# Graph attention on eight cores: another split of the weighing among four engines, and other fills between gathers

### What is the reference?

```python
h = relu(layernorm(x))                       # x: 8192 x 256, h projected: 8 heads x 32
h = (h @ W.T).reshape(n, 8, 32)
attn = s_src[:, None, :] + s_dst[None, :, :] + adj[:, :, None] * We[:, 0] + be
attn = where(adj > 0, attn, -inf)            # about 33 neighbours in a row of 8192
attn = softmax(leaky_relu(attn, 0.2), axis=1)
out = x + einsum('ijh,jhd->ihd', attn, h).reshape(n, 256) + relu(layernorm(x)) @ Wr.T + br
```

### Which lines change?

GpSimd weighs 16 slots of tiles 0 to 4 (12 of tile 5, 4 of tile 6, none of tile 7), where it weighed 20 of tiles 0 to 5. VectorE still weighs 20 slots of tiles 0 to 5 and 36 of tile 6; ACT weighs 4 of tiles 0 to 4 and 8 of tile 5. The fill grows from 224 to 320 elements, and 8 new fills stand between the gathers of tile 7. In tile 6 VectorE adds the second half of a group of weighed slots to the first (`fold`), so that TensorE adds up half of them.

```diff
-SHARE = 20
-SHARE_LATE = 4
-OWN = STRIDE - SHARE
-POOLED = 20
+OWN = 20
+POOLED = 16
+POOLED_LATE = (12, 4, 0)
 LENT = 8
-ENDS = 3
+ENDS = 2
...
-        idle = sb("idle", [P, 224])
+        idle = sb("idle", [P, 320])
...
         def own(t):
-            return STRIDE - (SHARE_LATE if t == T - 2 else SHARE)
-        def scaled(t):
-            return STRIDE if t >= T - 2 else OTHERS
+            return STRIDE - POOLED_LATE[1] if t == T - 2 else OWN
+        def pooled(t):
+            return POOLED if t < T - 3 else POOLED_LATE[t - T + 3]
+        def others(t):
+            return STRIDE - pooled(t)
...
                     if t == 0 or t == 1 and s < STRIDE - LENT:
                         space(STRIDE * t + s)
+                    if t == T - 1 and 2 * pooled(T - 3) - LENT <= s < STRIDE - LENT and s % 2 == 1:
+                        space(2 * STRIDE - LENT + (s - 2 * pooled(T - 3) + LENT) // 2)
                     j = s - STRIDE + LENT
-                    if 0 < t < T - 1 and j >= 0 and due(j):
+                    if t > 0 and j >= 0 and due(j):
                         if j * POOLED < STRIDE:
                             pool.wait_ge(d_ok, 2 * t - 1)
-                        weigh_pooled(t - 1, OTHERS + j * POOLED // STRIDE)
+                        weigh_pooled(t - 1, others(t - 1) + j * POOLED // STRIDE)
                     j = s + LENT
-                    if t > 1 and j < STRIDE and due(j):
-                        weigh_pooled(t - 2, OTHERS + j * POOLED // STRIDE)
+                    if t > 1 and j < STRIDE and due(j) and j * POOLED // STRIDE < pooled(t - 2):
+                        weigh_pooled(t - 2, others(t - 2) + j * POOLED // STRIDE)
+            for n in range(LENT * POOLED // STRIDE, pooled(T - 2)):
+                weigh_pooled(T - 2, others(T - 2) + n)
...
-                weigh_shared(t, own(t), scaled(t), a_ok)
+                weigh_shared(t, own(t), others(t), a_ok)
...
-                add(t, slots[:, at + LEAD:at + GS, :]).then_inc(sum_ok, 1)
+                add(t, slots[:, at + LEAD:at + (half(LEAD, GS) if t == T - 2 else GS), :]).then_inc(sum_ok, 1)
                 pe.wait_ge(w_ok, 3 * t + 2)
-                add(t, slots[:, at + GS:at + own(t), :]).then_inc(sum_ok, 1)
+                add(t, slots[:, at + GS:at + (half(GS, own(t)) if t == T - 2 else own(t)), :]).then_inc(sum_ok, 1)
...
+            def fold(t, s0, s1, done):
+                at, n = row(t, s0), half(s0, s1) - s0
+                V.tensor_tensor(slots[:, at:at + n, :], slots[:, at:at + n, :], slots[:, at + n:at + 2 * n, :],
+                                ALU.add).then_inc(done, 1)
...
-                for s0, s1, done in ((0, LEAD, lead_ok), (LEAD, GS, w_ok), (GS, own(t), w_ok)):
-                    weigh_slots(t, s0, s1, done)
+                if t < T - 2:
+                    for s0, s1, done in ((0, LEAD, lead_ok), (LEAD, GS, w_ok), (GS, own(t), w_ok)):
+                        weigh_slots(t, s0, s1, done)
+                else:
+                    weigh_slots(t, 0, LEAD, lead_ok)
+                    v.wait_ge(d_ok, 2 * t + 1)
+                    for n, (s0, s1) in enumerate(((LEAD, GS), (GS, own(t)))):
+                        weigh_slots(t, s0, s1, late_ok)
+                        v.wait_ge(late_ok, n + 1)
+                        fold(t, s0, s1, w_ok)
```

More of the change, by code:

```diff
@@ L36 @@
 HOISTED = 2
-SHARE = 20
-SHARE_LATE = 4
-OWN = STRIDE - SHARE
-POOLED = 20
+OWN = 20
+POOLED = 16
+POOLED_LATE = (12, 4, 0)
 LENT = 8
-ENDS = 3
-OTHERS = STRIDE - POOLED
-ACT_SUM = 4 if OTHERS > OWN else 3
-NG = ACT_SUM + POOLED // 4
+ENDS = 2
+NG = 8
 FIRST = 36
@@ L228, in own, with half, summed @@
         def own(t):
-            return STRIDE - (SHARE_LATE if t == T - 2 else SHARE)
-        def scaled(t):
-            return STRIDE if t >= T - 2 else OTHERS
-        def shared_before(t):
-            return sum(scaled(i) - own(i) for i in range(t)) // STEP
+            return STRIDE - POOLED_LATE[1] if t == T - 2 else OWN
[3 more added lines that the diff above has]
+            return STRIDE - pooled(t)
+        def shared_before(t):
+            return sum(others(i) - own(i) for i in range(t)) // STEP
+        def half(s0, s1):
+            return (s0 + s1) // 2
+        def summed(t, s):
+            if s < GS:
+                return 1
+            if s < own(t):
+                return 2
+            after = (others(t) - s - 1) // STEP if s < others(t) else (STRIDE - s - 1) // STEP
+            if s < others(t):
+                return 4
+            return NG if after == 0 else 3 + (others(t) > own(t)) + pooled(t) // STEP - after
         def x_at(n):
@@ L303, in build @@
         filled = sem("filled")
+        late_ok = sem("late_ok")
         sum_ok = sem("sum_ok")
@@ L446, in wait_free @@
             def wait_free(t, s):
[L448 to L453, removed]
+                if s == 0 or summed(t, s) > summed(t, s - 1):
+                    pool.wait_ge(sum_ok, NG * t + summed(t, s))
             def due(j):
@@ L770, in sums @@
                     add(t, lap_slots[:, 0:SHORT - STRIDE, :]).then_inc(sum_ok, 1)
-                for s in range(own(t), scaled(t), STEP):
+                for s in range(own(t), others(t), STEP):
                     pe.wait_ge(a_ok, shared_before(t) + (s - own(t)) // STEP + 1)
[L773 to L777, removed]
+                    last = add(t, slots[:, at + s:at + s + STEP, :])
+                if others(t) > own(t):
+                    last.then_inc(sum_ok, 1)
+                for s in range(others(t), STRIDE, STEP):
+                    if s == others(t) + ENDS * STEP and t + 3 < T:
                         turn_end(t + 3)
-                    pe.wait_ge(g_ok, POOLED * t + s - OTHERS + STEP)
-                    add(t, slots[:, at + s:at + s + STEP, :], stop=(s + STEP == STRIDE)).then_inc(sum_ok, 1)
+                    pe.wait_ge(g_ok, sum(pooled(i) for i in range(t)) + s - others(t) + STEP)
+                    add(t, slots[:, at + s:at + s + STEP, :], stop=(s + STEP == STRIDE)).then_inc(
+                        sum_ok, summed(t, s) - (summed(t, s - STEP) if s > others(t) else 3 + (others(t) > own(t))))
             def sums_in_parts():
```

### What does the profiler show before the change?

How to read it: one execution, slowest core, us unless ns; L and a number is a source line. 1 busy time by engine, 2 the same in 40 slices (tenths; PEclk the granted TensorE clock), 3 DMA queues, 4 the chain that set the end, 5 groups by cost and what they waited for, 6 DMA issues and landing times.

```text
span 687.2 us, 5911 instructions; the slowest of 8 cores (629.6 to 687.2 us)
## 1 busy us (share of the span) xinstructions
PE 354.0 (52%) x1380; PEld 275.5 (40%) x1380; DVE 454.2 (66%) x1577; ACT 130.2 (19%) x313; POOL 471.0 (69%) x614
## 2 busy tenths in 40 slices
PE   4978998100000066248344832944484284259695
PEld 3856885100000055126234721832372173138474
DVE  5577989444236998399766988796898830629043
ACT  1423541120000020002006004200200240314521
POOL 2523416888873058887888888888888888886620
PEclk9989999755555579569856955875695577559799
DMA  7599748673331613336533843753333333333210
GB/s 253 157 319 335 270 160 313 197 268 90 102 87 47 245 49 87 87 92 236 178 95 92 335 94 88 263 172 87 95 89 90 89 94 89 91 92 106 84 56 12
DMA packets 28418, 99.37 MB, mean 145 GB/s; under 512 B 7249, under 2 KB 10962, under 8 KB 27602
## 3 DMA queue, kind: packets, MB, share of 16 engines
q0 software_dynamic: 16512, 46.52, 24.6%
q1 hardware_dynamic: 11282, 52.31, 21.2%
q10 hardware_dynamic: 576, 0.00, 0.0%
HBM read 88.98 MB, written 9.83 MB: 144 GB/s over the span
## 4 chain that ended last, share of the span: by engine, by line
POOL 42%; DVE 19%; issue 16%; PE 14%; DMA 5%; another core or an unknown queue 1%; DVEq 1%; ACT 1%; ACTq 0%; SPq 0%
POOL gath L443 31%; POOL gath L462 10%; PE p_h L746 9%; DVE top_v L899 6%; DVE top_j L905 4%; PE p_h L712 4%; DMA gath<-in_x_dram 3%; DMA h_rows<-gath 2%; DVE key_hi L960 1%; PE p_tr L700 1%; DVE stats L852 1%; DVE key_lo L960 1%; DVE list_hi L955 1%; DVE list_lo L955 1%
## 5 line engine op out<-in xcount | busy, mean ns | idle before, releaser
L443 POOL DMA_INDIRECT gath<-h_rows,idx x344 | 334.7, 973 | 94.0 <-issue 72.1
L746 PE MATMUL p_h<-gath,ident 128*128 128x264 f32 x876 | 248.6, 449 | 207.0 <-POOL gath L462 103.5
L746 PEld LDWEIGHTS p_h<-gath,ident 128*128 128x128 f32 x876 | 191.6, 223 | 260.4 <-POOL gath L462 110.7
L905 DVE FIND_INDEX8 top_j<-top_v,adj_t 128x8 uint32<-128x256 f32 x256 | 101.9, 421 | 15.7 <-issue 15.7
L462 POOL TENSOR_TENSOR gath<-gath 128x256 f32<-128x256 f32 x120 | 77.8, 648 | 37.6 <-ACT gath L610 35.4
L899 DVE MAX8 top_v<-adj_t 128x8 f32<-128x256 f32 x256 | 86.4, 409 | 16.6 <-issue 12.5
L1056 DVE TENSOR_TENSOR gath<-gath,p_tr 128x1024 f32<-128x1024 f32 (+4 forms) x33 | 86.6, 2668 | 5.2 <-ACT p_tr L609 4.7
L609 ACT ACTIVATE p_tr<-z 128x512 f32<-128x512 f32 x7 | 4.2, 601 | 392.6 <-DVE z L1045 344.2
L434 POOL TENSOR_SCALAR gath<-gath,rstd,nmr 128x256 f32<-128x256 f32 x64 | 35.3, 562 | 53.7 <-PE p_tr L700 34.7
L712 PE MATMUL p_h<-gath 128*128 128x264 f32 (+1 forms) x256 | 67.9, 412 | 7.7 <-ACT gath L558 7.7
L712 PEld LDWEIGHTS p_h<-gath 128*128 128x128 f32 x256 | 49.2, 202 | 16.2 <-ACT gath L558 8.5
(11 more groups left out here) (141 smaller groups left out, 322.8 us busy)
## 6 DMA issues: line engine op xcount, KB each, us to landing
adj_t<-in_adj_dram SPq DMA_DIRECT2D x6, 4096.0 KB
h_rows<-gath SPq DMA_DIRECT2D x16, 528.0 KB, 3.7
adj_t<-in_adj_dram SPq DMA_DIRECT2D x16, 512.0 KB, 15.8
gath<-in_x_dram SPq DMA_DIRECT2D x3, 2048.0 KB, 15.5
gath<-h_rows,idx POOLq DMA_INDIRECT x344
gath<-in_x_dram SPq DMA_DIRECT2D x2, 512.0 KB, 8.7
gath<-in_x_dram SPq DMA_DIRECT2D x1, 1024.0 KB, 12.5
out_dram<-o_buf SPq DMA_DIRECT2D x8, 128.0 KB
```

The lines of the kernel that those rows point to most:

```text
L443: pool.indirect_dma_start(slots[:, row(t, s), :], None, h_rows[:, :], bass.IndirectOffsetOnAxis(ap=idx[:, t % 2, s:s + 1], axis=0)).then_i ...
L746: last = mm(p_a[t % 2], ident[:, :], rows[:, s, :], start=(first and s == 0), stop=(stop and s == n - 1))
L905: last = V.max_index(top_j[:, TOP * n:TOP * n + TOP], top_v[:, TOP * n:TOP * n + TOP], adj_t[:, t % 2, n * SEG:(n + 1) * SEG])
```

### How long did it take before?

| | |
|---|---|
| times of three runs | 749.34, 689.22, 691.54 us (median 691.54) |
| profiled execution | 688.75 us, span of its slowest core, core 5: 687.2 us |
| spans of cores 0, 1, 2, 3 | 629.6, 630.3, 637.7, 636.0 us |
| spans of cores 4, 5, 6, 7 | 630.3, 687.2, 635.0, 672.0 us |
| busy on core 5 | GpSimd 471.0 us (69%), VectorE 454.2 (66%), TensorE 354.0 (52%), ACT 130.2 (19%) |
| VectorE busy on core 5, 150 to 210 us | 22.14 of 60 us, 75 instructions |
| VectorE busy on core 0, 149 to 210 us | 47.10 of 61 us, 177 instructions |
| ended last, core 5 | GpSimd 42%, VectorE 19%, issue 16%, TensorE 14% |

### Faster or slower?

The edit saved 5.5% of the run time.

Against the kernel before, on the same chip, the changed kernel took 0.945 of the time (95% interval 0.939 to 0.951): executions of 646 to 654 us where the kernel before took 683 to 692 us. The other six of its ten executions took 659 to 712 us, five of them over 690, with the cores of one die slower than the rest, and the ratio leaves such executions of both kernels out. Over all ten the medians are 689.8 us before and 675.0 us after. The kernel before took 665 to 704 us there, median 674.5.

A forecast was written before the change was run, and what follows sets the result against it. Core 5 was taken as the bound, by VectorE until 246 us, GpSimd to about 613, then TensorE; 15.6 us less, 4.8 back and 8 less at the end made about 19, a 668 span; forecast 667 us, range 630 to 686.

The forecast's parts named there:

- The likeliest case is that the gaps mostly stay: Tiles 0 and 1, core 5: VectorE's unexplained idle gaps mostly remain despite longer fills; the kernel takes 667 us.
- The case named beside it: Longer fills end VectorE's gaps; core 5 loses about 43 us of delay against core 0, pays 9.3 us: 635 us.
- the 19 us of the forecast: Total gain predicted on core 5 from fewer GpSimd weighings, new fills and a shorter end, to a span of 668 us.
- faster: The predicted outcome that the changed kernel is faster by over 2%, given a chance of 0.77.
- GpSimd loses 24 of 120 weighings, 15.6 us: Second stage, 246 to about 613 us, limited by GpSimd: 24 weighings of 0.65 us go, all on core 5's chain.
- the forecast of this stage: Second stage of core 5: 15.6 us less for weighings, 4.8 us given back by eight new fills in tile 7.
- 8 us less at the end, by the backlog of TensorE: End of core 5: tile 5 ready about ten gathers sooner, 16 products spared, TensorE's backlog goes; about 8 us less.
- The longer fills cost 72 x 0.13 = 9.3 us where there is no wait: Tiles 0 and 1: GpSimd pays 9.3 us; core 5's wait covers it, on other cores it eats the gain.
- over 40: Time in us that cores other than core 5 were said to have in hand against the cost of longer fills.
- The other side: ACT's 32 added instructions a tile, or a shifted beat, bring gaps to a further stage: 692 us; slower by over 2% 0.05.

### Why was the prediction partly right?

The main cause of the gain is that the longer fills in the first two tiles keep VectorE out of its gaps (idle time between instructions for which the profile shows nothing that it waited for), and with that the rest of the change begins to pay. On the late core of the second chip, core 3, VectorE was busy for 17.34 of the 60 us from 150 to 210 us with the short fill, and GpSimd waited 27.8 us for the first weights; with the long fill it was busy for 51.53 us and the wait was gone. With the long fill alone the whole kernel fell from 674.5 to 659.4 us. With all the rest of the change and the short fill it took 674.2 us, and with both it took 639.0 us, in one execution. In the trace of the kernel before on the first chip it is core 5 that is late, in the same way: VectorE busy for 22.14 of these 60 us, a wait of 33.35 us, and 687.2 us in all, where core 0 took 629.6.

- *"The likeliest case is that the gaps mostly stay", 667 us.* This step failed. In the first two tiles the gaps went as long as there were fills, and the kernel took 646 to 654 us on the first chip and 639 us on the second. The case named beside it, that the fills end the gaps and the time is about 635 us, is what happened, 4 us below the second chip and over 10 below the first. The step also had the wrong price: where the gaps did stay, with the short fill, the rest of the change gained nothing (674.2 us against 674.5), not the 19 us of the forecast. So it is in part luck that "faster" was right and that the time lay within the range. That VectorE's idle time had no releaser and stood beside dense gathers was a sign that the gathers' spacing governs it, and it deserved more weight than the chance it got. The median over every execution on the first chip, 675.0 us, was near 667 for another reason: five of the ten took 691 to 712 us. In the trace of the changed kernel that took 704 us there, GpSimd of core 5 waited 6.6 us for the first weights and 19.5 us for weights at 304 us, so the longer fill does not rule such waits out.
- *GpSimd loses 24 of 120 weighings, 15.6 us.* Right. From the first gather of tile 2 to that of tile 7, GpSimd of core 5 took 308.0 us before and 295.5 us with the new split and the short fill: 12.5 us for 20 weighings, 0.63 us each. The group of weighings fell from 77.8 to 60.1 us. With the eight new fills at 4.8 us the forecast of this stage was 10.8 us, and core 5 of the second chip, which has no gaps and makes the most gathers, 344, took 635.7 us with the short fill against 646.4: 10.7 us.
- *8 us less at the end, by the backlog of TensorE.* Mis-sized, and different by core. On core 5 it was 21.4 us from the last gather to TensorE's last sum before, and 21.6 us after: TensorE now waits 19.77 us for the last rows, and landing, scores and weighing take the time that the backlog took. TensorE of core 5 also lost 7.0 us in eight gaps after 600 us before, and none after, which the forecast did not see. Cores with fewer gathers at the end did gain. With the long fill in both kernels, the time from the last gather to the end of the span fell from 42.9 us (657.8 - 614.9) to 27.3 us (635.3 - 608.0) on core 3 and from 35.4 to 25.4 us on core 7.
- *The longer fills cost 72 x 0.13 = 9.3 us where there is no wait.* Mis-sized: a fill grew by 0.082 us (300 to 382 ns), 72 x 0.082 = 5.9 us, and core 7 lost 6 us when the kernel before got the long fill. Core 7 had 15 us in hand (687.2 - 672.0), not over 40, but it was late by the gaps itself.
- *The other side: ACT's added instructions fall into gaps too, its sums come late and GpSimd waits.* The mechanism is real, its price small: on core 3, 32 weighings of ACT took 14.7 us where they take 6.94 us on core 5, and GpSimd's waits for TensorE grew from 6.6 us in the kernel before with the long fill to 12.4 us, with single waits of up to 3.4 us. On core 5 they were 1.4 us.

That the rest of the change was worth 2 us on the late core with the short fill and 22.5 us with the long one is measured. Of the 22.5 us, 6.9 came by an earlier last gather (614.92 to 608.05 us) and 15.6 by the shorter end. Why so little of it is left with the short fill stays open: GpSimd's waits for TensorE on that core are the same, 11.8 and 12.4 us.

What the gaps are inside the chip stays open too. A longer pause also spreads the gathers' transfers, and no run separates the two. The Trainium skill, "SBUF — State Buffer", section "SBUF: two separate sides", says that VectorE and GpSimd take turns on a shared pair of ports by an exclusive lock. This lock alone does not agree with the traces: ACT and TensorE show starts of the same kind, and longer fills, which are instructions of GpSimd themselves, left VectorE fewer gaps and not more. The Trainium skill, "Runtime: NRT & Kernel Launch", section "Instruction fetch mechanics", says that instructions come in blocks through DMA queues and that a branch can stall their fetch. The page of the kernel before shows 48 such DMA packets, 0.53 MB, and that of the changed kernel without gaps on core 5 shows 49; no run here tells whether they are late in the gaps.

### What carries over to other kernels?

Where an engine is idle, the profile names nothing that it waits for, and GpSimd issues gathers one after another meanwhile, measure the kernel with pauses of several lengths between the gathers: here 82 ns more in each of 72 places cost a core without gaps 6 us, and brought the late one 15 us on balance. Look at every core, and on more than one chip: the cores that were late were 5 and 7 on one chip and 1 and 3 on others, and relief for the engine that seems busiest was worth nothing (674.2 us against 674.5) until they were cured. Compare a core with itself on the same chip: core 5, late on the first chip, had no gaps on the second whatever the fill, so that its two traces alone would have shown an effect of the chip as one of the change. Work given to a third engine as many small instructions (32 for four slots) puts that engine's starts on the path too.

### What did the runs show of the hardware?

Starts that were about 0.73 us or 1.46 us apart were seen on VectorE, ACT and TensorE alike while GpSimd issued gathers. In the kernel before, the timeline of ACT and TensorE on core 5 near its end, with gathers every 1.21 us and no fills:

```profile
640.16 0.32 ACT L620 ACTIVATE gath<-gath 128x32 f32<-128x32 f32 x1 [0.42 <-issue]
640.18 0.38 PE L746 MATMUL p_h<-gath,ident 128*128 128x264 f32 x1 [1.01 <-issue]
640.88 0.32 ACT L620 ACTIVATE gath<-gath 128x32 f32<-128x32 f32 x1 [0.40 <-issue]
640.91 0.49 PE L746 MATMUL p_h<-gath,ident 128*128 128x264 f32 x1 [0.35 <-issue]
641.60 0.32 ACT L620 ACTIVATE gath<-gath 128x32 f32<-128x32 f32 x1 [0.39 <-issue]
642.33 0.32 ACT L620 ACTIVATE gath<-gath 128x32 f32<-128x32 f32 x1 [0.41 <-issue]
```

ACT and TensorE start together, 0.02 to 0.03 us apart, and ACT keeps steps of 0.72 to 0.73 us. The same ACT instruction ran every 0.22 us on the same core at 596 us (32 in 6.89 us). The gaps of the first two tiles fell on cores 5 and 7 of one chip and on 1 and 3 (without fills 0 to 3) of others, cores of one die each time. On core 3 of the changed kernel they set in 1.5 us after the start of the last fill (210.81 us, first gap ending at 212.31). Gathers on core 5 began every 1.22 us without fills, every 1.42 us with fills of 224 elements, every 1.50 us with 320 and every 1.63 us with 480. A fill of 224, 320 and 480 elements a partition took 300, 382 and 518 ns, and one of 320 on a single partition 354 ns: 127 partitions fewer save 28 ns, and 160 elements more cost 136 ns.
